# Eight of each head pair's seventeen value steps moved from the projection stretch into the attention steps

**Profiler page.** How to read it: one execution, slowest core, us unless ns; L and a number is a source line. 1 busy time by engine, 2 the same in 40 slices (tenths; PEclk the granted TensorE clock), 3 DMA queues, 4 the chain that set the end, 5 groups by cost and what they waited for, 6 DMA issues and landing times. The chain is left out here.

```text
span 614.9 us, 16279 instructions; the slowest of 8 cores (612.5 to 614.9 us)
## 1 busy us (share of the span) xinstructions
PE 547.9 (89%) x6538; PEld 427.8 (70%) x6538; DVE 487.9 (79%) x718; ACT 390.8 (64%) x797; POOL 204.7 (33%) x249
## 2 busy tenths in 40 slices
PE   0338999999999999999999999999999997885786
PEld 0335689668957976896689569857976896564784
DVE  7998878887977987797879788877988775664786
ACT  0546677568666856775687568667856763472774
POOL 5136740372056007502720471066017301130222
PEclk9857999999999999999999999999999999765999
DMA  8921641262145116502640452154016201980000
GB/s 199 237 33 36 159 118 28 65 146 76 28 103 127 56 36 142 126 11 65 145 103 27 93 132 64 31 122 110 3 26 144 65 3 28 284 254 1 2 3 9
DMA packets 48490, 52.85 MB, mean 86 GB/s; under 512 B 7584, under 2 KB 35616, under 8 KB 47904
## 3 DMA queue, kind: packets, MB, share of 16 engines
q1 hardware_dynamic: 48416, 51.83, 34.5%
HBM read 23.36 MB, written 0.13 MB: 38 GB/s over the span
## 5 line engine op out<-in xcount | busy, mean ns | idle before, releaser
L664 DVE TENSOR_TENSOR PL<-PR 128x1024 f16<-128x1024 f32 x136 | 166.3, 1228 | 39.6 <-ACT PR L498 38.6
L651 DVE TENSOR_REDUCE maxes<-psS 128x2 f32<-128x1024 f32 x128 | 150.8, 1219 | 31.6 <-PE psS L807 31.6
L498 ACT ACTIVATE PR<-psS 128x1024 f32<-128x1024 f32 x136 | 139.7, 1027 | 45.8 <-PE psS L819 45.7
L380 POOL TENSOR_TENSOR K_lo<-Kf,K_hi 128x512 f16<-128x512 f32 x56 | 64.6, 1154 | 229.9 <-ACT Kf L464 228.3
L387 POOL TENSOR_TENSOR VP<-Vf,VP 128x256 f16<-128x256 f32 x136 | 92.3, 679 | 43.9 <-ACT VP L491 30.8
L830 PE MATMUL psK<-VP,PR 128*128 128x129 f16 x1088 | 84.6, 220 | 0.2 <-ACT PR L498 0.2
L819 PE MATMUL psS<-QA,KS 128*128 128x256 f16 x544 | 81.9, 273 | 0.9
L819 PE MATMUL psS<-QB,KU 65*128 65x256 f16 x544 | 80.6, 272 | 0.0
L830 PEld LDWEIGHTS psK<-VP,PR 128*128 128x128 bf16 x1088 | 71.5, 98 | 6.4 <-ACT PR L498 1.9
L725 PE MATMUL psV<-Wqkv_hi,XT_hi 128*128 128x128 f16 x544 | 75.0, 219 | 0.7
L725 PE MATMUL psV<-Wqkv_lo,XT_hi 128*128 128x128 f16 x544 | 74.8, 219 | 0.0
(11 more groups left out here) (261 smaller groups left out, 868.7 us busy)
## 6 DMA issues: line engine op xcount, KB each, us to landing
W_late<-in_experts SPq DMA_DIRECT2D x11, 768.0 KB, 13.3
KS<-K_hi SPq DMA_DIRECT2D x64, 128.0 KB, 2.3
KS<-K_lo SPq DMA_DIRECT2D x64, 128.0 KB, 2.4
KU<-K_hi SPq DMA_DIRECT2D x64, 128.0 KB, 2.4
W_early<-in_experts SPq DMA_DIRECT2D x6, 768.0 KB, 6.0
W_early<-in_ctx SPq DMA_DIRECT2D x4, 1024.0 KB, 11.2
Wqkv_raw<-in_L_xattn_Wkv SPq DMA_DIRECT2D x16, 128.0 KB, 2.9
Wqkv_raw<-in_L_xattn_Wq SPq DMA_DIRECT2D x8, 128.0 KB, 2.2
```

What stands on the lines that cost most here:

```text
L380: nc.gpsimd.tensor_tensor(K_lo[:, slot, cols], Kf[:, u % 2, 0:unit_width(u)], K_hi[:, slot, cols], ALU.subtract).then_inc(k_lo2, 1)
L498: nc.scalar.activation(PR[:, buf, :], psS[:, buf, :], ACT.Exp, scale=S_SCALE).then_inc(probs, 1)
L651: nc.vector.tensor_reduce(maxes[:, u, 2 * i:2 * i + 2], guesses[:, 2 * i:2 * i + 2, :], AX.X, ALU.max).then_inc(guess_read, 1)
L664: nc.vector.tensor_tensor(PL[:, buf, :], PR[:, buf, :], hi, ALU.subtract).then_inc(rest, 1)
```

**Old kernel.**

| what | before |
|---|---|
| time, median of 3 (range) | 617.81 us (617.58 to 618.0) |
| span of the profiled execution, slowest core | 614.9 us (cores: 612.5 to 614.9) |
| PE (TensorE matmul) busy | 547.9 us (89%) |
| DVE (VectorE) busy | 487.9 us (79%) |
| ACT (ScalarE) busy | 390.8 us (64%) |
| POOL (GpSimd) busy | 204.7 us (33%) |
| mean granted TensorE clock, core 4 | 0.947 |

**Computes.**

```python
def _L0_xattn_ref(x, latents, ln_m_g, ln_m_b, ln_l_g, ln_l_b, Wq, Wkv, Wout):
    heads, dim_head = (16, 64)
    x = layer_norm(x, ln_m_g, ln_m_b)              # 4 x 4096 x 256
    lat = layer_norm(latents, ln_l_g, ln_l_b)      # 4 x 256 x 256
    q = lat @ Wq
    kv_input = jnp.concatenate([x, lat], axis=1)   # 4352 keys
    k, v = jnp.split(kv_input @ Wkv, 2, axis=-1)
    ...
    attn = softmax(einsum('bhid,bhjd->bhij', q, k) * dim_head ** -0.5)
    return merge(einsum('bhij,bhjd->bhid', attn, v)) @ Wout
```

**Change tried.** Values 0 to 5 are projected among the key units, 6 to 8 in the three places between the stretches, and values 9 to 16 one by one behind attention steps 2 to 9. ScalarE copies each out behind the exponential of the same step. The transposed output of the pair before moves to other columns of its PSUM bank, and TensorE waits for its copy before the first late value step.

```diff
-VALUES = (2, 1, 2, 1, 2, 1, 2, 3)
-EARLY_V = NS - 1
+VALUES = (1, 1, 0, 1, 1, 1, 0, 1)
+
+EARLY_V = 8
...
+        def late_value(s):
+
+            v = EARLY_V - 1 + s
+            return v if s >= 2 and v < NS else None
...
-        psO = psV[:, 0, 0:NLAT]
+        psO = psV[:, 0, NLAT:2 * NLAT]
...                                             # ScalarE, attention steps
                         if s == 0:
                             value_step(EARLY_V)
+                        if late_value(s) is not None:
+                            value_step(late_value(s))
                         if s == OUTPUT_STEP and p > 0:
...                                             # TensorE, attention steps
                     for s in range(2, NS):
                         attend_step(s, s % 2)
+                        if s == OUTPUT_STEP + 1 and p > 0:
+                            pe.wait_ge(o_copied, p)
+                        if late_value(s) is not None:
+                            value_step(late_value(s))
```

**Outcome.** Slower: a run takes 3.3% more time than it did.

The changed kernel takes 637.75 us (median of 8 runs, 637.48 to 638.25) against 617.72 us for the kernel before on the same chip: 20.0 us more, a ratio of 1.0327 with a 95% interval of 1.0315 to 1.0338. The profiled execution took 637.99 us, with a span of 636.2 us on its slowest core. In some runs the cores of one die are held at a lower clock than the others: the ratios leave such runs out, the spans of cores 0 to 3 given further down leave out those in which these cores were held, and the medians of times leave out none.

What follows compares the result with a forecast made beforehand. TensorE was taken to bound both stretches, with VectorE's maxima limiting projection's saving: +5.5 us in attention and -2.8 us in projection make +2.7 us a pair, +21.6 us over eight pairs, so 639 us, range 633 to 647 us.

Steps and rivals of the forecast that it cites:

- Attention is held by TensorE and stays so: Attention stretch: TensorE, busy for all 24.3 us, stays the bound; eight added value steps add about 5.5 us to a pair.
- the 0.67 to 0.70 us that was forecast: Attention: TensorE time of one value step, from units with two steps (3.30 us) against one (2.60 us).
- 25.5 us were expected from its single copies: Attention: ScalarE's 19.2 us plus eight times two copies (393 and 402 ns) makes 25.5 us, fitting into 29.8 us.
- The risk named for the slow side: Attention: ScalarE's late copies could delay exponentials by 0.1 to 0.2 us in each of 64 steps, 6 to 12 us more.
- Projection is held by VectorE's maxima: Projection stretch: first to last maximum falls from about 23.3 to 20.5 us, saving 2.8 us; TensorE idles for 2.7 us.
- A key unit left without a value step falls to VectorE's 2.36 us.: Projection: the two units with no value step fall only to 2.36 us, the time of VectorE's two maxima.
- The other unit without a value step and the last unit behind it take 2.36 + 2.8 = 5.16 us.: Projection's end: 2.36 us for the unit without value step; the last waits for 2.36 us maxima and 0.41 us low part.
- Sum: +2.7 us in a pair, 21.6 us in eight, 639 us.: Whole kernel: +5.5 - 2.8 = +2.7 us a pair; eight pairs give +21.6 us, so 639 us.
- The way out, VectorE keeping up once the value steps are gone, at 617.8 us.: Projection: with maxima hidden, 5.5 us off equals 5.5 us added, staying at 617.8 us; chance 0.02 for within 0.2%.

**Why the prediction was right.**

The main cause of the 20.0 us: TensorE was busy nearly all the time before, in both stretches, and the change moves eight value steps of 0.67 us out of the projection stretch, where VectorE, busy for 83% of the time, was close behind it, into attention, where TensorE had no idle time to fill. In each of the eight pairs attention grew by all of their 5.4 us; projection shrank by only 2.7 us, because VectorE's maxima of the rough scores then held it. With the maxima cut to half of the keys, on another chip, the same change cost nothing (614.0 us against 614.2 us with the same cut and without the change, and 614.45 us for the kernel before; these are spans of cores 0 to 3, whose clock was not held back there). This shows that the loss hangs on the length of the maxima, and that late value steps cost nothing measurable beyond their TensorE time.

Point by point, as it was predicted:

- **Attention is held by TensorE and stays so: +5.5 us in a pair.** Measured +5.37 us (24.27 to 29.64 us, TensorE busy in all of it), 0.67 us for each of eight steps, the lower end of the 0.67 to 0.70 us that was forecast; the rows named for it give 0.70 us alone. ScalarE's work grew from 19.2 to 23.7 us in 29.6 us, where 25.5 us were expected from its single copies: here copies that follow each other overlap in part, starting 0.28 us apart at 0.38 us each. Its timeline after shows it idle in each late step, before the copy of the values:

```profile
208.83 1.02 ACT L504 ACTIVATE PR<-psS 128x1024 f32<-128x1024 f32 x1
210.20 0.38 ACT L496 ACTIVATE Vf<-psV 128x256 f32<-128x256 f32 x1 [0.35 <-PE psV L733]
210.48 0.39 ACT L497 ACTIVATE VP<-psV 128x256 f16<-128x256 f32 x1
210.75 0.42 ACT L509 ACTIVATE Wqkv_hi<-Wqkv_raw 128x256 f16<-128x256 f32 x1
211.08 1.02 ACT L504 ACTIVATE PR<-psS 128x1024 f32<-128x1024 f32 x1
```

  Exponentials are 2.25 us apart, 1.58 us of an attention step and 0.67 us of a value step. The risk named for the slow side, copies that delay the exponentials, did not come.
- **Projection is held by VectorE's maxima: 20.5 us from the first maximum to the last, 2.8 us saved.** Measured 20.58 us and 2.70 us (23.28 us before). TensorE's idle time there is 2.4 us, 2.7 us were forecast. The total is right, but two of its terms are not, and they cancel:
  - *A key unit left without a value step falls to VectorE's 2.36 us.* It did not in the middle of the stretch. That unit and the next took 5.24 us together (first maxima at 242.25 and 247.49), where 2.36 + 2.60 = 4.96 us were forecast and 3.30 + 2.60 = 5.90 us had been before: of the two value steps taken out, only one came back. TensorE waited 0.51 us for VectorE inside the unit, did the next unit's keys and value step only then, and VectorE in turn stood idle for 0.62 us.
  - *The other unit without a value step and the last unit behind it take 2.36 + 2.8 = 5.16 us.* They took 4.87 us (252.73 to 257.60): four maxima that follow each other without a wait start some 1.13 us apart, though one alone is shown with 1.22 us, and the low part too overlaps its neighbours.

  The first is 0.28 us too short, the second 0.29 us too long. That the sum of the stretch came out within 0.1 us is luck.
- **Sum: +2.7 us in a pair, 21.6 us in eight, 639 us.** Measured +2.66 us in a pair, 21.3 us between the two profiled spans and 20.0 us between the medians of the times.
- **The way out, VectorE keeping up once the value steps are gone, at 617.8 us.** It is real with maxima of 0.69 us instead of 1.22 us: the run with them cut to half the keys is that case. For full maxima the numbers of the kernel before spoke against it, with 19.5 us of VectorE's work for some 17.9 us that TensorE would have left.

So the mechanism is as it was forecast: TensorE holds attention, VectorE's maxima hold projection. What missed is how the wait is passed on inside the stretch, unit by unit. Beside it the value step was put at 0.69 instead of 0.67 us, worth 1 us in all, and the saving 0.1 us a pair too high, 0.8 us in all, the other way.

The same step missed again, and this time nothing cancelled it, in a kernel with only four late value steps, one taken from each key unit that had two. The last of the four, at the last unit, had been expected to give back 0.4 us and gave back nothing: TensorE waited 0.48 us for VectorE, and three value steps stood behind that wait, so that VectorE had to wait for them in turn (5.2 us measured on cores 0 to 3, 0 to 3 us expected). In a kernel with the four taken from the end of the stretch instead, a fall of the clock, worth some 5 us, was not thought of.

**What to carry to other kernels.**

When one engine is busy in every stretch, moving its work between stretches can at best break even: price the stretch that gets the work at its full cost, and the one that gives it only down to the floor of the second engine there. That floor has to be taken unit by unit, since a wait inside one unit is not made up by slack in another: four late value steps a pair cost 5.2 us when one was taken from each of the four units that had two, and 19.8 us (some 5 us of it a clock that fell) when three of them were taken from behind the last unit, where they had covered VectorE's last maxima. Work that looks like a queue's leftover at the end of a stretch may be what hides another engine's tail.

**What the runs showed of the hardware.**

**A clock that halves behind a short slack stretch, but not behind every one.** In the kernel with four late value steps, one from the last key unit and three from behind it, TensorE waits for VectorE three times in a row at the end of each projection stretch, for 0.47, 0.83 and 0.74 us. Around these waits in one pair on core 0, in windows of one microsecond (window, length, busy us of PE, PEld, DVE, ACT and POOL, granted clock, DMA share, GB/s):

```profile
197.00:198.00 1.00, 0.39 (x2) 0.10 (x2) 1.00 (x2) 0.31 (x2) 0.71 (x2) 1.00 0.47 104
198.00:199.00 1.00, 0.38 (x4) 0.14 (x4) 1.00 (x2) 0.00 (x0) 0.04 (x1) 1.00 0.92 211
199.00:200.00 1.00, 0.26 (x4) 0.26 (x4) 1.00 (x3) 0.00 (x0) 0.00 (x0) 0.99 0.90 203
200.00:201.00 1.00, 1.00 (x11) 0.87 (x8) 1.00 (x1) 0.00 (x0) 0.00 (x0) 0.50 0.96 215
...
202.00:203.00 1.00, 1.00 (x8) 0.44 (x5) 0.00 (x0) 0.54 (x2) 0.38 (x1) 0.50 0.05 8
203.00:204.00 1.00, 1.00 (x15) 0.86 (x14) 0.41 (x1) 0.36 (x1) 0.27 (x1) 0.80 0.15 35
```

After three microseconds in which TensorE was busy for 0.39, 0.38 and 0.26, the granted clock was 0.50 (1.2 GHz, the lower of its two levels) for over 3 us and then 1.00 (2.4 GHz) again. From the last rough scores to the two score parts that open attention it took 5.31 us here and 4.04 us in a pair where the clock stayed at 1.00: 1.3 us for one drop. It came in every second pair, four of eight, so 5.1 us in all. With the 15.7 us that the move itself costs by the trace (+2.0 us in each pair) that is 20.8 us, beside the 19.8 us measured against the kernel before. The other four pairs had the same three waits and kept 1.00 throughout:

```profile
257.00:258.00 1.00, 0.54 (x4) 0.10 (x2) 1.00 (x2) 0.54 (x2) 0.71 (x2) 1.00 0.25 59
258.00:259.00 1.00, 0.17 (x6) 0.14 (x4) 1.00 (x2) 0.00 (x0) 0.28 (x1) 1.00 0.89 199
259.00:260.00 1.00, 0.26 (x5) 0.05 (x2) 1.00 (x2) 0.00 (x0) 0.00 (x0) 1.00 0.89 207
```

So the slack alone does not decide it; what makes the pairs alternate is open. In the changed kernel of this study, where a value step stands before the last of its waits (0.44, 0.65 and 0.73 us), the granted clock of core 0 stayed at 1.00 in both stretches of all pairs. The Trainium skill (TensorE: Matmul & The Clock Gate, "Part 1: The HAM clock gate (the "warmup" mystery)") says that "the default state is throttled, and activity releases the throttle"; the trace agrees in that the clock fell only behind slack and returned under full work.

**A die held back together for a while.** On the chip of the experiments cores 4 to 7 were all at 0.81 in the same window while cores 0 to 3 stood at 1.00, with the same program (the kernel before with maxima over half of the keys; core 3, then core 4):

```profile
69.00:74.00 5.00, 5.00 (x50) 2.81 (x48) 2.22 (x4) 3.63 (x10) 3.55 (x5) 1.00 0.58 134
...
69.00:74.00 5.00, 5.00 (x49) 3.21 (x49) 1.29 (x2) 3.25 (x9) 2.73 (x4) 0.81 0.50 111
```

From 79 us on core 6 was back at 1.00 and stayed there in the next 75 us, under the same load; from 200 to 480 us its mean was 0.99. Cores 4 to 7 needed 618.4 us in that execution and cores 0 to 3 614.3 us. The same page and part of the Trainium skill name a limit of the peak current that takes a whole die to 13/16 of the clock once three of its cores run dense matmuls, and holds it there while the load lasts. That fits the 0.81 of all four cores here, but not its length: here it ended while the load went on, and cores 0 to 3 of the same chip in these windows and core 0 of the chip on which the change was measured, in both stretches of all pairs, before and after the change, were at 1.00. Cores 4 to 7 of the chip of the experiments took 616.2 us with the change and the cut maxima, 619.6 us with the cut alone and 621.7 us in the kernel before (medians over runs of their median). Why they differ is left open; it was not tried.
